# Attention scores of a fused transformer block: stacked bf16 parts through DRAM, or fp32 on 32-row tiles

**Trace summary.** How to read it: one execution, slowest core, us unless ns; L and a number is a source line. 1 busy time by engine, 2 the same in 40 slices (tenths; PEclk the granted TensorE clock), 3 DMA queues, 4 the chain that set the end, 5 groups by cost and what they waited for, 6 DMA issues and landing times.

```text
span 213.9 us, 4654 instructions
## 1 busy us (share of the span) xinstructions
PE 167.7 (78%) x1624; PEld 130.7 (61%) x1624; DVE 135.7 (63%) x393; ACT 97.2 (45%) x250; POOL 91.7 (43%) x193
## 2 busy tenths in 40 slices
PE   0625581997938985898996969978899999899960
PEld 0513361776726764675774747755689888698850
DVE  2385464636953773367966747769653897357893
ACT  2321012446724575154572857898446223524321
POOL 2086403257250668513756755889153200302004
PEclk9995555558985999679999999999999999999996
DMA  5628859887780068185483870000000000010001
GB/s 134 222 88 210 213 127 242 314 169 207 223 152 2 3 209 161 53 230 91 151 174 57 246 126 5 2 5 3 2 3 0 0 0 3 0 49 5 0 0 49
DMA packets 27353, 21.01 MB, mean 98 GB/s; under 512 B 1602, under 2 KB 26434, under 8 KB 27330
## 3 DMA queue, kind: packets, MB, share of 16 engines
q1 hardware_dynamic: 26898, 19.86, 36.9%
q10 hardware_dynamic: 432, 0.86, 1.5%
HBM read 13.70 MB, written 6.82 MB: 96 GB/s over the span
## 4 chain that ended last, share of the span: by engine, by line
DMA 36%; PE 34%; DVE 12%; SPq 6%; issue 6%; ACT 2%; POOL 1%; DVEq 0%; POOLq 0%; ACTq 0%
DMA k_stack<-parts_dram 19%; DMA parts_dram<-k_parts 13%; DMA x_sb<-in_x 4%; PE s_qk L786 3%; PE o_ps L909 3%; SPq L350 3%; PE s_qk L781 3%; PE oT_ps L923 2%; SPq L336 2%; PE s_kq L813 2%; PE m_ps L923 2%; DVE q_stack L1163 2%; PE s_qk L895 2%; PE s_qk L897 2%; PE s_qk L896 2%
## 5 line engine op out<-in xcount | busy, mean ns | idle before, releaser
L1030 DVE TENSOR_REDUCE negmax<-s_qk 128x4 f32<-128x512 f32 x64 | 43.2, 688 | 38.2 <-PE s_qk L786 37.9
L613 ACT ACTIVATE probs<-s_kq 128x512 f32<-128x512 f32 x64 | 38.2, 604 | 15.5 <-PE s_kq L813 14.1
L786 PE MATMUL s_qk<-k_stack,q_stack 72*128 72x128 bf16 x256 | 29.9, 251 | 12.5 <-DMA k_stack<-parts_dram 11.7
L786 PEld LDWEIGHTS s_qk<-k_stack,q_stack 72*128 72x128 bf16 x256 | 21.4, 112 | 21.9 <-DMA k_stack<-parts_dram 10.5
L813 PE MATMUL s_kq<-q_stack,k_stack 74*128 74x128 bf16 x256 | 27.5, 237 | 0.0
L495 POOL TENSOR_SCALAR_AFFINE_SELECT probs<-probs 128x512 f32<-128x512 f32 x32 | 20.8, 656 | 9.7 <-ACT probs L613 9.6
L831 PE MATMUL o_ps<-probs,v_aug 128*9 128x128 f32 x512 | 21.8, 286 | 1.1 <-POOL probs L495 1.0
L489 POOL TENSOR_SCALAR ms<-ss 128x1 f32<-128x1 f32 (+2 forms) x14 | 3.2, 226 | 45.1 <-ACT junk L665 40.5
L813 PEld LDWEIGHTS s_kq<-q_stack,k_stack 74*128 74x128 bf16 x256 | 19.7, 108 | 3.0 <-issue 1.1
L620 ACT CAST maxrow<-m_ps 32x128 bf16<-32x128 f32 x16 | 4.1, 254 | 36.0 <-PE m_ps L798 36.0
L781 PE MATMUL s_qk<-causal_bf,ident_bf 128*128 128x512 bf16 x32 | 13.1, 408 | 7.7 <-DMA k_stack<-parts_dram 7.7
(11 more groups left out here) (173 smaller groups left out, 407.0 us busy)
## 6 DMA issues: line engine op xcount, KB each, us to landing
parts_dram<-k_parts SPq DMA_DIRECT2D x8, 576.0 KB, 3.8
q_stack<-parts_dram SPq DMA_DIRECT2D x24, 192.0 KB
k_stack<-parts_dram SPq DMA_DIRECT2D x24, 192.0 KB
parts_dram<-q_parts SPq DMA_DIRECT2D x8, 192.0 KB, 2.5
gate_w<-in_gate SPq DMA_DIRECT2D x1, 768.0 KB, 6.6
up_w<-in_up SPq DMA_DIRECT2D x1, 768.0 KB, 8.7
down_w<-in_down SPq DMA_DIRECT2D x1, 768.0 KB, 7.2
ctxT_sb<-in_ctxT SPq DMA_DIRECT2D x2, 256.0 KB, 7.1
```

Of the source, the lines that this page charges most:

```text
L613: act.activation(probs[:, i % 2, QH * P * q:QH * P * (q + 1)], s_kq[:, bank(q)], ACT.Exp, scale=SCALE).then_inc(exp_done, 1)
L786: mm = pe.matmul(o[:, n], q_stack[0:SROWS, p, h, c], k_stack[0:SROWS, p, h, c], start=not causal, stop=True, skip_group_check=causal)
L1030: dve.tensor_reduce(negmax[:, i % 2, QH * q:QH * (q + 1)], s_qk[:, bank(q)].rearrange("p (h k) -> p h k", h=QH), AX_X, ALU.max, negate=Tru ...
```

**Starting point.**

- time, median of 3 runs (lowest to highest): 219.55 us (216.77 to 220.68)
- span of the profiled execution: 213.9 us
- PE busy, PE weight load busy: 167.7 us (78%), 130.7 us (61%)
- DVE, ACT, POOL busy: 135.7, 97.2, 91.7 us
- granted TensorE clock, mean of 0 to 20, 20 to 40, 40 to 60, 60 to 100, 100 to 200 us: 0.88, 0.50, 0.77, 0.83, 1.00
- HBM read and written: 13.70 MB, 6.82 MB

**Computes.**

```python
# L0_xattn: 16 heads of 8
Q = _split_heads(query @ Wq.T + bq); K = _split_heads(key @ Wk.T + bk); V = _split_heads(value @ Wv.T + bv)
scores = jnp.einsum('bhqd,bhkd->bhqk', Q, K) * scale
attn = jax.nn.softmax(scores, axis=-1)
x = jnp.einsum('bhqk,bhkd->bhqd', attn, V)
...
return x @ Wo.T + bo
# L0_ffn, dense path, causal
scores = jnp.einsum("bqhd,bkhd->bhqk", q, k) / np.sqrt(hd)
scores = jnp.where(causal, scores, min); attn = softmax(scores)
o = jnp.einsum('bhqk,bkhd->bqhd', attn, v).reshape(b, s, d)
h = x + rmsnorm(o @ wo, attn_norm_w)
ffn = silu(h @ w1) * (h @ w3) @ w2
return h + rmsnorm(ffn, ff_norm_w)          # plus rmsnorm(sum of the top 2 of 8 experts of x)
# all
x = x + xattn(layernorm(x), ctx)
x = x + ffn(layernorm(x))
```

**Modification.** The split into bf16 parts, the DRAM scratch and the stacks go. q and k stay in fp32 with the features on the partitions. Heads lie 8 partitions apart, so one 32-partition group holds four heads. A copy of k (on GpSimd) and of q (on VectorE) is made for each of the four heads of a group, zero outside that head's 8 partitions. One fp32 matmul then takes 32 rows of q against the four masked copies of k side by side (512 columns), and likewise with k and the copies of q. Minus the maximum comes in by a second bf16 matmul of two rows, whose right side a small transfer places on partitions 32g and 32g+1. Each half item fills both banks of its score tensor. V gets 32 columns per head: 8 or 16 of zeros and values, and ones, so that values and the repeated sums of two heads land in one 32-partition group by accumulation, transposed as the projection needs it. The sums reach the partitions of the values by a stream shuffle inside each group; the two transposes and one copy per item go. The projection accumulates over two matmuls with the rows of Wo reordered on the host. The bias of V goes through Wo into a row that is added to x with `bo`. Expert blocks come before the dense blocks, and ten blocks are placed in the last slots.

```diff
-        q_stack = sb("q_stack", [P, NP, H, 2 * P], BF16)
-        k_stack = sb("k_stack", [P, NP, H, 2 * P], BF16)
-        v_aug = sb("v_aug", [P, B, H, DK + 1])
+        q_sb = sb("q_sb", [P, NP, 2 * P])
+        k_sb = sb("k_sb", [P, NP, 2 * P])
+        qm = sb("qm", [P, NP, R, 2 * P])
+        km = sb("km", [P, NP, R, 2 * P])
+        v_aug = sb("v_aug", [P, B, H, 32])
...
-                for n in range(QH):
-                    h = QH * q + n
-                    mm = pe.matmul(o[:, n], q_stack[0:SROWS, p, h, c], k_stack[0:SROWS, p, h, c],
+            def scores_for_max(i, half):
+                u = 2 * i + half
...
+                if u:
+                    pe.wait_ge(max_done, u)
...
+                for n in range(2):
+                    g = 2 * half + n
+                    mm = pe.matmul(s_ps[:, 4 * P * n:4 * P * (n + 1)].rearrange("p (r k) -> p r k", r=R),
+                                   q_sb[rows32(g), p, c], km[rows32(g), p, :, c],
                                    start=not causal, stop=True, skip_group_check=causal)
...
+            def scores_for_exp(i, half):
...
+                if u:
+                    pe.wait_ge(exp_done, u)
+                for n in range(2):
+                    g = 2 * (1 - half) + n
+                    pe.matmul(t_ps[:, 4 * P * n:4 * P * (n + 1)].rearrange("p (r q) -> p r q", r=R),
+                              k_sb[rows32(g), p, c], qm[rows32(g), p, :, c], start=True, stop=False)
+                if half == 0:
+                    pe.wait_ge(neg_in[i % 2], 32 * (i // 2 + 1))
+                for n in range(2):
+                    g = 2 * (1 - half) + n
+                    mm = pe.matmul(t_ps[:, 4 * P * n:4 * P * (n + 1)], ones_bf[32 * g:32 * g + 2, :],
+                                   negrow[32 * g:32 * g + 2, i % 2].rearrange("p r q -> p (r q)"),
+                                   start=False, stop=True)
                 mm.then_inc(sk_ready, 1)
...
+            def probs_v(i, half):
...
+                for a in range(2):
+                    for n in range(4):
+                        h = 8 * u + 4 * a + n
+                        mm = pe.matmul(o_ps[32 * n:32 * (n + 1), cols(u)], v_aug[:, b, h, :], probs[:, i % 2, cols(h)],
+                                       start=(a == 0), stop=(a == 1))
...
+            def mask_k(f):
...
+                for r in range(R):
+                    ins = pool.tensor_scalar(km[:, p, r, :], k_sb[:, p, :], mask4[:, r:r + 1], None, ALU.mult)
...
+            def mask_q(f):
...
+                dve.tensor_tensor(qm[:, p, :, :],
+                                  q_sb[:, p, :].rearrange("p (a n) -> p a n", a=1).broadcast_to([P, R, 2 * P]),
+                                  mask4[:, :].rearrange("p (r a) -> p r a", a=1).broadcast_to([P, R, 2 * P]),
+                                  ALU.mult).then_inc(qm_ready, 1)
...
             def reciprocal(i):
-                dve.wait_ge(oT_ready, 2 * (i + 1))
-                v = oT_ps[:, :].rearrange("p (h d) -> p h d", h=H)
-                dve.reciprocal(rsum[:, i % 2, :], v[:, :, DK]).then_inc(rec_done, 1)
+
+                dve.wait_ge(o_out, i + 1)
+                dve.stream_shuffle(l_sb[:, i % 2, :], o_sb[:, i % 2, :], TO_VALUES).then_inc(l_moved, 1)
...
+                dve.reciprocal(rl[:, i % 2, :], l_sb[:, i % 2, :]).then_inc(rec_done, 1)
...
+        BLOCKS = [(c, j) for c in range(NC) for j in (*range(ND, NJ), *range(ND))]
+        EARLY = {NI + GAP: (0,), NI + GAP + 1: (1,), NI + GAP + 3: (2, 3), NI + GAP + 4: (4, 5),
+                 NI + GAP + 5: (6, 7), NI + GAP + 6: (8, 9)}
...
             for n in range(SLOTS):
                 at(scores_for_max, item_at(n), 0)
+                at(scores_for_exp, item_at(n - 2), 0)
                 at(max_transpose, item_at(n - 1))
...
+                at(probs_v, item_at(n - 3), 0)
+                at(project_o, item_at(n - 5))
+                front_round(n, 0)
                 at(scores_for_max, item_at(n), 1)
...
                 at(scores_for_exp, item_at(n - 2), 1)
...
+                at(probs_v, item_at(n - 3), 1)
+                front_round(n, 1)
+                for J in EARLY.get(n, ()):
+                    ff_block(J)
```

More of the change, by code:

```diff
@@ L167, in build @@
         ln2_ready = sem("ln2_ready")
[L168 to L181, removed]
+        f_full = sem("f_full")
+        xT_sb = sem("xT_sb")
+        k_ready = sem("k_ready")
+        q_ready = sem("q_ready")
+        km_ready = sem("km_ready")
+        qm_ready = sem("qm_ready")
         v_ready = sem("v_ready")
@@ L231, in build @@
         stored = sem("stored")
+        TO_VALUES = [16 + n % 16 for n in range(32)]
         def pair_cols(p):
@@ L237, in cols, with pair_of @@
             return slice(P * b, P * (b + 1))
[L239 to L263, removed]
+        def pair_of(i):
+            return (i % B) // 2, slice(P * (i % 2), P * (i % 2 + 1))
+        SLOTS = NI + GAP + 7
         def item_at(slot):
@@ L269, in item_at, with cross_at @@
             return slot - GAP if B + GAP <= slot < NI + GAP else None
-        def cross_at(slot, odd=None):
+        def cross_at(slot):
             i = item_at(slot)
-            return i if i is not None and i < B and odd in (None, i % 2) else None
+            return i if i is not None and i < B else None
         def self_at(slot):
@@ L278, in self_at @@
             return i if i is not None and i >= B else None
[L280 to L286, removed]
         def at(stage, which, *args):
@@ L307, in front_k_ps @@
[L307 to L320, removed]
+        X_OF = {(0, 1): 2, (2, 1): 3} | {(2 * p + 7, 1): NP + p for p in range(NP)}
+        KQ_OF = {(1, 0): 2, (3, 0): 3} | {(2 * p + 8, 0): NP + p for p in range(NP)}
@@ new lines, in build @@
+        V_OF = {(0, 0): 0, (1, 1): 1, (2, 0): 2, (3, 1): 3} | {(2 * p + 8, 1): NP + p for p in range(NP)}
+        H_OF = {(2 * p + 15 + GAP, 0): p for p in range(NP)}
+        ROUNDS = [("x", 0), ("kq", 0), ("x", 1), ("kq", 1)]
+        for n in range(SLOTS):
+            for place in range(2):
+                for kind, table in (("x", X_OF), ("kq", KQ_OF), ("v", V_OF), ("h", H_OF)):
+                    if (n, place) in table:
+                        ROUNDS.append((kind, table[n, place]))
+        rank = {which: n for n, which in enumerate(ROUNDS)}
@@ new lines, in evac_h, with evac_round, exps @@
+            def evac_h(p):
+                act.wait_ge(f_full, rank["h", p] + 1)
+                if p >= 2:
+                    act.wait_ge(hsplit, p - 1)
+                act.copy(hT[:, p % 2, :], f_ps[:, 0:2 * P]).then_inc(hT_sb, 1)
+            def evac_round(n, place):
+                at(evac_x, X_OF.get((n, place)))
+                at(evac_kq, KQ_OF.get((n, place)))
+                at(evac_v, V_OF.get((n, place)))
+                at(evac_h, H_OF.get((n, place)))
+            def exps(i, half):
+                act.wait_ge(sk_ready, 2 * i + half + 1)
@@ L689, in _ @@
-            evac_xnT(0)
-            evac_k(0)
-            evac_q(0)
-            evac_k(1)
-            evac_xnT(1)
-            evac_q(1)
+                if n == NE + 1:
+                    moe_squares(c)
+                if c and n == 1:
+                    dense_squares(c - 1)
+            evac_x(0)
+            evac_kq(0)
+            evac_x(1)
+            evac_kq(1)
             for n in range(SLOTS):
-                at(evac_hT, hfront_of(n - 1))
+                at(evac_o, item_at(n - 4))
+                evac_round(n - 1, 1)
+                at(exps, item_at(n - 2), 0)
@@ new lines, in round_h, with front_round @@
+            def round_h(p):
+                pe.wait_ge(h_ready, 2 * p + 2)
+                pe.wait_ge(*front_read("h", p))
+                for t in range(2):
+                    mm = pe.transpose(f_ps[:, cols(t)], hh[:, 2 * p + t, :], ident[:, :])
+                mm.then_inc(f_full, 1)
+            def front_round(n, place):
+                at(round_x, X_OF.get((n, place)))
+                at(round_kq, KQ_OF.get((n, place)))
+                at(round_v, V_OF.get((n, place)))
+                at(round_h, H_OF.get((n, place)))
@@ new lines, in bias_row, with rows32 @@
+            def bias_row():
+                pe.wait_ge(bv_set, 1)
+                for u in range(2):
+                    mm = pe.matmul(m_ps[:, 0:P], bv_wide[:, u, :], wo[:, u, :], start=(u == 0), stop=(u == 1))
+                mm.then_inc(bo_ps, 1)
+            def rows32(g):
+                return slice(32 * g, 32 * (g + 1))
+            def scores_for_max(i, half):
+                u = 2 * i + half
+                p, c = pair_of(i)
+                if half == 0 and i % 2 == 0:
+                    pe.wait_ge(q_ready, i // 2 + 1)
+                    pe.wait_ge(km_ready, i // 2 + 1)
+                if u:
+                    pe.wait_ge(max_done, u)
@@ L822, in probs_v @@
+            def probs_v(i, half):
+                b, u = i % B, 1 - half
+                if half == 0:
```

(128 more changed lines are left out.)

826 lines of the change are left out of this document (288 added, 538 removed).

**Outcome.** The edit cost 18.7% of the run time.

The changed kernel takes 259.46 us (258.39 to 260.58) against 219.69 us: ratio 1.187, 95% interval 1.178 to 1.197, slower by 39.8 us. The forecast was 198 us, range 179 to 221.

A forecast was written before the change was run, and what follows sets the result against it. Where the change acts, the prediction took the kernel to be bound by the score operands' trips through DRAM. From 219.5 us it took 8 (start), 11 (items) and 3 (tail) to reach 198 us, range 179 to 221.

The forecast's parts named there:

- The DRAM trips: Score operands' trips through DRAM: 32% of the chain, about 68 us, which the change takes away.
- Row groups overlap: Item scores on TensorE: eight fp32 matmuls, 6.8 us in series, 2.5 to 3.4 us with two- to threefold overlap.
- the named rival: Row groups do not overlap as column groups do: items at about 9 us, 245 us; slower by over 2% had chance 0.13.
- TensorE's part of an item: Scores of an item on TensorE: 2.5 to 3.4 us, against 3.1 us before; two transposes per item also go.
- the price of a slot: Sixteen item slots, bound by engines: 6.0 to 6.3 us an item, 0.7 us less over 16, so 11 us.
- The start: First scores, needing only fp32 projections and masked copies: at 17 us, 8 us earlier than 24.7 us.
- a half clock in the first slots: First slots: a half clock would cost time like the row-group rival, more weakly; no separate chance given.
- The tail: Behind the last row-maximum copy, 75 us, mostly feed-forward blocks: more early blocks fill it better, 3 us gained.

The follow-up runs named there:

- another order on GpSimd: Changed kernel with both cheap stand-ins, GpSimd doing layer norm power and normalisation of o ahead of the feed-forward weight splits: 228.15 us, ratio 1.042.

**Why the prediction was wrong.**

**The DRAM trips were read rightly, and they went.** The forecast said that the trips of the score operands through DRAM held about 68 us of the old chain of waits. In the changed kernel DMA holds 3% of it, 8 us, nearly all the loads of the inputs. But the time on that chain did not come back as speed: other work took its place.

**Row groups overlap, as forecast, and the named rival did not happen.** The forecast let fp32 matmuls on different 32-row groups overlap two- to threefold, 2.5 to 3.4 us an item; its rival was that they do not, with 9 us an item and 245 us. Four 512-column fp32 matmuls, two for the maxima and two for the exponentials, took 1.13 us together at full clock, 2.3 us an item, where the forecast's estimate of 0.85 us each in series would make 6.8. The Trainium skill's page "TensorEngine Tiling (Array Packing)", section "Key Properties", says that different tiles can load weights and multiply in parallel; by that rule, the trace agrees. The time landed above the rival's 245 us by another cause: with every score matmul left in place and two other operations made cheap, 30.5 us came back.

**TensorE's part of an item was too low all the same.** Worked out from the timeline as the time in which at least one of them ran, the fp32 score matmuls take 3.6 us an item on average, since they also run at half clock and in pairs without partners; the old ones took 3.1. The second, bf16 matmul of each bank, which brings in minus the maximum (0.38 us for two at full clock), was not priced: with it and the causal mask the scores take 4.8 us an item for 3.5 before. TensorE as a whole was busy for 6.7 us an item, more than the forecast gave to the whole item. What this costs was not shown: with half of the score columns left out the kernel took 256.13 us for 259.46, but the granted clock fell with them, and TensorE was busy for no less time.

**The step that failed is the price of a slot.** The forecast gave VectorE, GpSimd and ScalarE 5 to 5.5 us of work an item by estimate, listed no operation, and took 6.0 to 6.3 us for the item as if all this ran side by side. That was to save 11 us over the sixteen items; they took 21.9 us more. Two of the sums were near (VectorE 5.6, GpSimd 4.7; ScalarE had only 3.0 us), but the item took 8.2 us, longer than any engine's work, because the engines work in order and wait for each other at long operations. Two of these the change brought in, and both stand in the loop:

- The reciprocal. Before, it worked on 128x16 sums, 0.25 us; now the sums are spread over 128x256 and it takes 1.753 us, 16 times, 28.0 us. On VectorE it stands between the maxima of one item and those of the next, and the normalised output and the projection on TensorE wait for it. With a plain copy in its place the kernel took 242.14 us: 17.3 us, the largest single part shown, and 18.1 us when the copies of k are short as well (247.05 to 228.93).
- The masked copies of k. GpSimd needs 0.92 us for one copy of 256 columns that multiplies by a mask column, and 1.1 us more for the one that meets VectorE's mask multiplication, so some 4.2 us a pair, in front of the pair's first scores. The forecast priced neither. Written as two operations with immediates, and without the masking, the copies took 0.405 us and the kernel 247.05 us, 12.4 us less. Of this 5.1 us is shown to be their length (252.16 us with unmasked copies of 0.85 us, the same data), 3.6 us of it ahead of the first maxima. The other 7.3 us came with k left unmasked in slow copies, which shortens GpSimd's work by only some 2 us; the profiled run of it had a granted clock of 0.96 for 0.86 in the item stretch. This part has no settled cause.

**The main cause of the measured outcome**: the 128x256 reciprocals and the masked copies of k, long operations on engines that work in order. Cheap stand-ins for the two together took the kernel from 259.46 to 228.93 us, 30.5 of the 39.8 us lost. The profile has the same in order: the item went from 8.2 to 7.1 us, the tail from 90.2 to 82.0. How much of the gain is waits that went and how much the higher clock that came with them (0.97 for 0.86 in the item stretch) is not separated, and the 7.3 us above are in it.

**The start went the other way too.** The forecast had the first scores at 17 us, 8 us earlier than before. TensorE did begin them at 19.6 us, 5.1 us earlier than the old 24.7. But their first reduction came at 28.1 us against 25.3, since VectorE sat behind clears that GpSimd made only after two sets of copies of k (4.6 and 3.6 us), and the first row-maximum copy 6.3 us later than before, in place of 8 us earlier. With short copies the first reduction came at 23.9 us. The forecast named a half clock in the first slots as a lesser risk. The rows show its like: each of the first four pairs of maxima matmuls, up to 39 us, took 2.07 or 2.08 us, and a pair by itself later 1.13. The profile reads a granted clock of 1.00 for both, so that reading can't be trusted at the start. The second of the four:

```profile
29.36 2.08 PE L697 MATMUL s_ps<-km,q_sb 32*128 32x512 f32 x4 [6.51 <-DVE negmax L881]
```

**The tail** was to gain 3 us through ten early feed-forward blocks in place of five. It lost 14.8 us. In it TensorE is busy for 73 us against 65, at a clock of 0.89 against 0.97, and it waits 4.3 us for normalised outputs and 5.4 us for the last inputs of the feed-forward blocks. How much the order of the blocks costs by itself was not tried.

**What stays open.** With both stand-ins the kernel is still 4.7% slower than the one before, some 10 us. By the profiles about half of this lies in the tail (82.0 us for 75.4), 4 us in the stretch of the items and 2 us ahead of it. Half of the fp32 score columns left out (228.74 us) and another order on GpSimd (228.15 us) were not told apart from it. Waiting by single banks took 240.29 us: the score matmuls then overlapped less, and TensorE was busy for 21.7 us more. None of the three took more than 3 us from TensorE, which is busy for 86% of the item stretch with the stand-ins, so TensorE's work, and the turns that it and the reductions take at a full score tensor, stay as rivals. Removing all of the DRAM traffic of the scores brought no gain here even without the two heavy operations: the old item took 6.9 us with its trips, and the new one takes 7.1 without them.

**What to carry to other kernels.**

A large share of the chain of waits that is removed is worth only the distance to the next chain, so lay out one slot of the new kernel, engine by engine, in order, with each new operation priced from a row of the same form and size before trusting the sum of an engine. Spreading per-head sums over the partitions of the values saves transposes but multiplies the elements of the reciprocal by 16: taking the reciprocal before the spread, where the layout permits, is what suggests itself; it was not tried here. Before operations are added to cut traffic, ask on which in-order engine they stand and which loop waits behind them. And look at the granted clock of an experiment that leaves work out: here half of the score columns went, and TensorE was busy for longer.

**What the runs showed of the hardware.**

- GpSimd's time for a 128x256 fp32 copy depends on its form: 922 ns (one multiplication by a column), 852 ns (one by an immediate), 405 ns (multiplication and addition, both immediates), medians of 32. Two operations were faster than one.
- A copy took up to 1.43 us in place of 0.405 (2.00 in place of 0.92 with the mask column), when VectorE's 128x1024 mask multiplication of 1.25 us ran beside it. The timeline with both stand-ins has such a set at 2.51 us beside that multiplication,

```profile
76.91 2.51 POOL L360 TENSOR_SCALAR km<-k_sb 128x256 f32<-128x256 f32 x4 [2.16 <-ACT k_sb L491]
77.12 1.26 DVE L863 TENSOR_TENSOR qm<-q_sb,mask 128x1024 f32<-128x1024 f32 x1 [0.52 <-ACT q_sb L492]
```

  and one at 1.51 us without it. The Trainium skill's page "SBUF — State Buffer", section "SBUF: two separate sides", describes a port pair that VectorE or GpSimd locks for a whole instruction while the other is blocked, also when a VectorE operation has two inputs in SBUF and the GpSimd one reads SBUF. The trace agrees in size: about 1.0 us more for the set, beside a multiplication of 1.26 us. No run here takes that multiplication away.
- VectorE's reciprocal took 1.753 us for 128x256 in fp32, a copy of the same size 0.29 us (median of 16), a factor of 6. The page "VectorE: DVE Perf Modes" of the Trainium skill, section "First, the fixed hardware budget", says that it runs as an iterative divide with a repeat count of 8; the trace shows the cost and not the mechanism.
- Eight instructions of four fp32 matmuls of 512 columns on four row groups ran in 1.13 us at full clock, 3.0 times faster than four times the 0.85 us estimated from matmuls of 256 columns. Two of them alone, on two row groups, took 1.13 us as well (at 85.0 us), so the two of the other tensor cost nothing on top.
- The granted clock in the item stretch fell when TensorE was given fewer columns, from 0.86 to 0.72 in the changed kernel and from 0.97 to 0.87 with the two stand-ins. Over the whole span of all runs the second pair stands apart (0.95 to 0.96 against 0.89 to 0.92), the first overlaps (0.82 to 0.91 against 0.77 to 0.89).
